# x0's rows read back by DMA from the dumped dense rows instead of turned on TensorE

**Profiler page.** How to read it: one execution, slowest core, us unless ns; L and a number is a source line. 1 busy time by engine, 2 the same in 40 slices (tenths; PEclk the granted TensorE clock), 3 DMA queues, 4 the chain that set the end, 5 groups by cost and what they waited for, 6 DMA issues and landing times.

```text
span 1671.8 us, 23407 instructions
## 1 busy us (share of the span) xinstructions
PE 1582.0 (95%) x6840; PEld 685.9 (41%) x6840; DVE 1140.2 (68%) x992; ACT 705.0 (42%) x981; POOL 752.2 (45%) x631
## 2 busy tenths in 40 slices
PE   0689999999999999999999999899999997999998
PEld 0233333333333333333333333333333335787886
DVE  3167878677878787878787878687878784434432
ACT  1333444343444344434443434344444423545443
POOL 7637474547474747474656555646562010000000
PEclk9899999999999999999999999999999998999999
DMA  4568798778787878888888788788887772232231
GB/s 91 109 162 198 187 201 189 160 188 203 184 193 192 197 191 197 193 186 197 191 195 187 189 193 194 158 194 189 189 195 194 183 176 77 87 102 92 85 112 40
DMA packets 111802, 277.59 MB, mean 166 GB/s; under 512 B 26035, under 2 KB 46803, under 8 KB 111703
## 3 DMA queue, kind: packets, MB, share of 16 engines
q1 hardware_dynamic: 98456, 270.11, 64.7%
q0 software_dynamic: 13312, 7.06, 5.3%
HBM read 270.03 MB, written 7.04 MB: 166 GB/s over the span
## 4 chain that ended last, share of the span: by engine, by line
PE 90%; issue 3%; ACT 2%; DVE 2%; another core or an unknown queue 1%; DMA 1%; SPq 0%; POOL 0%; ACTq 0%; DVEq 0%
PE y L636 41%; PE xn L630 21%; PE bc L750 15%; PE bc L616 5%; PE bc L623 4%; PE bc L599 2%; ACT sq L806 1%; PE bc L608 1%; DVE hp L554 1%; DMA deep_t<-diag_b 1%; DVE xb L554 1%; DVE x_lo L563 0%; PE xn L767 0%; DVE h_lo L586 0%
## 5 line engine op out<-in xcount | busy, mean ns | idle before, releaser
L554 DVE TENSOR_TENSOR hp<-bc,xk 128x1024 f32<-128x1024 f32 x384 | 449.8, 1219 | 294.9 <-PE bc L616 252.5
L554 DVE TENSOR_TENSOR xb<-xb,xk 128x1024 f32<-128x1024 f32 x448 | 577.5, 1347 | 25.5 <-issue 25.5
L443 POOL DMA_INDIRECT emb<-table,idx_stage x416 | 485.9, 1168 | 144.0 <-issue 129.1
L636 PE MATMUL y<-xb,w2s 128*64 128x512 f32 x1792 | 426.0, 602 | 0.3 <-ACT r L816 0.3
L630 PE MATMUL xn<-sq,w1s 128*128 128x512 f32 x768 | 369.8, 618 | 8.8 <-ACT sq L806 5.6
L636 PE MATMUL y<-hp,w2s 128*64 128x512 f32 x1536 | 370.0, 603 | 0.0
L806 ACT ACTIVATE sq<-bc 128x1024 f32<-128x1024 f32 x192 | 182.8, 1025 | 291.9 <-PE bc L623 269.2
L810 ACT ACTIVATE xk<-xn,bias 64x512 f32<-64x512 f32 x128 | 87.4, 683 | 386.1 <-PE xn L630 332.6
L458 POOL TENSOR_TENSOR r<-r 128x512 f32<-128x512 f32 x96 | 148.6, 1548 | 170.8 <-ACT r L816 118.9
L630 PEld LDWEIGHTS xn<-sq,w1s 128*128 128x128 f32 x768 | 138.4, 193 | 190.7 <-issue 175.3
L636 PEld LDWEIGHTS y<-xb,w2s 128*64 128x64 f32 x1792 | 117.8, 137 | 216.9 <-issue 198.6
(11 more groups left out here) (63 smaller groups left out, 1057.5 us busy)
## 6 DMA issues: line engine op xcount, KB each, us to landing
xb<-x_rows SPq DMA_DIRECT2D x896, 256.0 KB
w_raw<-W SPq DMA_DIRECT2D x32, 448.0 KB, 3.3
w_raw<-W SPq DMA_DIRECT2D x16, 512.0 KB, 3.3
emb<-table,idx_stage POOLq DMA_INDIRECT x416
x_rows<-deep_t SPq DMA_DIRECT2D x16, 384.0 KB
w_raw<-W SPq DMA_DIRECT2D x8, 256.0 KB, 2.7
hp<-select SPq DMA_DIRECT2D x2, 512.0 KB, 4.4
x_rows<-deep_t SPq DMA_DIRECT2D x16, 45.0 KB
```

The source lines that it names most:

```text
L443: nc.gpsimd.indirect_dma_start(out=emb[:, m, :], out_offset=None, in_=table, in_offset=bass.IndirectOffsetOnAxis(ap=idx_stage[:, m:m + 1], ...
L554: nc.vector.tensor_tensor(product(n)[:, :], x[:, :], xk[sl % 2][:, :], ALU.mult).then_inc(multiplied, 1)
L636: last = nc.tensor.matmul(y2[H * c:H * c + H, :], w2s[:, ORDER[n], :], src[:, c * CHUNK:(c + 1) * CHUNK], start=(n == 0), stop=(n == PAIRS ...
```

**Timings so far.**

| What | Value |
|---|---|
| time, median of 3 runs | 1659.2 us (1659.12 to 1661.25) |
| the profiled execution: its time, its span | 1673.59 us, 1671.8 us |
| granted TensorE clock, mean, share of full speed | 0.988 |
| TensorE busy | 1582.0 us, 95% |
| VectorE busy | 1140.2 us, 68% |
| GpSimd busy | 752.2 us, 45% |
| ScalarE busy | 705.0 us, 42% |
| DMA queue of SyncE | 98456 packets, 270.11 MB, 64.7% of 16 engines |
| a weight load of 256 KB, from issue to landing | 2.7 us |
| chain that ended last | TensorE 90%, issue 3%, ScalarE 2%, VectorE 2%, DMA 1% |

**Task.**

```python
emb = tables[feat_idx, sparse]                       # 2048 x 26 x 32
linear_out = lin_sparse_w[feat_idx, sparse].sum(-1) + dense @ lin_dense_w
x0 = xk = emb
for w, bb in ((conv1_w, conv1_b), (conv2_w, conv2_b)):
    hp = jnp.einsum('bhd,bmd->bhmd', xk, x0).reshape(-1, h * M, E)
    xn = jax.nn.sigmoid(jnp.einsum('oi,bid->bod', w, hp) + bb[None, :, None])
    xk = xn[:, :half]; res.append(xn[:, half:])
deep_x = jnp.concatenate([emb.reshape(-1, M * E), dense], axis=-1)
h1 = tanh(deep_x @ W1 + b1); h2 = tanh(h1 @ W2 + b2); h3 = tanh(h2 @ W3 + b3)
```

**Patch.**

`turn_x0`, `make_high`, `make_low`, `halves` and `idr` are gone. Each step's x0 rows are loaded from `x0_rows` twice, to even and to odd partitions, by 4 DMAs into one of two buffers; ScalarE writes a rounded copy and one times a column of 0 and -1, and GpSimd adds the two to `x0t` (the low part with its sign turned, which the matrix's -1 undoes). The dense rows are turned in three parts in step 1 instead of two in step 2. The order of a step's work, the pairs by TensorE and by DMA and the order of the gathers change. Each DMA copy's second field lands on partitions 32 to 95 and its first on the rest, in 3 DMAs instead of 2. The start turns the dense rows first and reads x0 back from their dump.

```diff
+QUARTER = P // 4
+PAIR_ROWS = ((1, slice(QUARTER, 3 * QUARTER)), (0, slice(0, QUARTER)), (0, slice(3 * QUARTER, P)))
...
-ORDER = [3, 10, 4, 0, 7, 11, 5, 1, 8, 2, 9, 12, 6]
-BY_PE = (3, 4, 7, 8, 9, 10)
+ORDER = [0, 1, 2, 3, 8, 4, 5, 9, 6, 7, 10, 11, 12]
+BY_PE = (3, 4, 6, 7, 9, 10)
...
     ("fill", (("K", 0), ("K", 1), ("K", 2))),
-    ("of_last", (9, 10, 11, 12)),
-    ("fill", (("T", 0), ("D", 0), ("D", 1))),
+    ("of_last", (8, 9, 10, 11, 12)),
+    ("fill", (("D", 0), ("D", 1), ("D", 2))),
+    ("fill", (3, 4)),
     ("first", 0),
-    ("fill", (3, 4)),
     ("of_this", (0, 1, 2)),
+    ("fill", (6, 7)),
     ("first", 1),
-    ("fill", (7, 8)),
-    ("of_this", (3, 4)),
     ("fill", (9, 10)),
-    ("of_this", (5, 6, 7, 8)),
+    ("of_this", (3, 4, 5, 6, 7)),
 )
-SL_DEEP = 2
-DEEP_PARTS = range(0, 4), range(4, KD)
+SL_DEEP = 1
+DEEP_PARTS = range(0, 3), range(3, 5), range(5, KD)
...
-AHEAD = 6, 14, 20
+AHEAD = 6, 15, 23
...
+            def load_rows(t, sl):
+                for c in range(2):
+                    first = sl * STEP_D + c * Q
+                    rows = x0_rows[bass.ds(t, 1), :, :].rearrange("t (m e) b -> (t m) e b", e=ROW)
+                    src = rows[:, first:first + Q, :].rearrange("m d b -> m (d b)")
+                    for half in range(2):
+                        start = H * c + half
+                        sp.dma_start(x0_raw[sl % 2][start:start + 2 * M:2, :], src).then_inc(x0_loaded[sl % 2], 16)
+
             def spread_by_dma(t, sl, i):
-                for f in range(2):
+                for f, parts in PAIR_ROWS:
...
-                    sp.dma_start(xb[i][H * f:H * f + H, :], row.to_broadcast([H, COLS])).then_inc(spread[i], 16)
+                    sp.dma_start(xb[i][parts, :], row.to_broadcast([parts.stop - parts.start, COLS])).then_inc(spread[i], 16)
...
-                    if sl == SL_DEEP + 1 and ahead > 0:
-                        dump(t + 1)
                     for i, n in enumerate(BY_DMA):
                         if not (is_first and sl == 0):
                             sp.wait_ge(contracted, contracted_by(s - 1, n))
                             hold()
                         spread_by_dma(t, sl, i)
-                if ahead > 0:
-                    await_dump(t + 1)
+                    if sl == SL_DEEP + 1 and ahead > 0:
+                        await_dump(t + 1)
+                    if sl < 2 or ahead > 0:
+                        sp.wait_ge(x0t_made, s + 1)
+                        hold()
+                        load_rows(t + (sl + 2) // STEPS, (sl + 2) % STEPS)
+                    if sl == SL_DEEP and ahead > 0:
+                        dump(t + 1)
...
+            def make_x0t(s, sl):
+                pool.wait_ge(x0_rounded, s + 1)
+                nc.gpsimd.tensor_tensor(x0t[sl][:, :], x0_high[:, :], x0_less[:, :], ALU.add).then_inc(x0t_made, 1)
...
+            def round_x0(t, sl, is_first=False):
+                s = t * STEPS + sl
+                act.wait_ge(x0_loaded[sl % 2], (t * (STEPS // 2) + (sl // 2 + 1)) * (16 * ROW_LOADS))
+                if not is_first:
+                    act.wait_ge(x0t_made, s)
+                nc.scalar.activation(x0_high[:, :], x0_raw[sl % 2][:, :], ACT.Copy)
+                nc.scalar.activation(x0_less[:, :], x0_raw[sl % 2][:, :], ACT.Copy, scale=low_of[:, :]).then_inc(x0_rounded, 1)
...
                             read_xn((sl + 1) % 2, (sl + 1) % STEPS, what)
-                            if what == 1 and sl == 1 and ahead > 0:
-                                make_high(t + 1)
+                            if what == 0 and (sl < 2 or ahead > 0):
+                                round_x0(t + (sl + 2) // STEPS, (sl + 2) % STEPS)
```

More of the change, by code:

```diff
@@ L33, with second_of_pair @@
 GROUPS = B // CHUNK
+QUARTER = P // 4
+PAIR_ROWS = ((1, slice(QUARTER, 3 * QUARTER)), (0, slice(0, QUARTER)), (0, slice(3 * QUARTER, P)))
+def second_of_pair(p):
+    return int(QUARTER <= p < 3 * QUARTER)
 ACCS = [(0, m) for m in range(F1N // P)] + [(1, m) for m in range(F2N // P)] + [(2, m) for m in range(F3N // P)]
@@ L38 @@
 assert len(ACCS) % 2 == 0
-PER_GROUP = 14
-PART = 16
-ORDER = [3, 10, 4, 0, 7, 11, 5, 1, 8, 2, 9, 12, 6]
-BY_PE = (3, 4, 7, 8, 9, 10)
+PER_GROUP = 16
+ORDER = [0, 1, 2, 3, 8, 4, 5, 9, 6, 7, 10, 11, 12]
+BY_PE = (3, 4, 6, 7, 9, 10)
 assert sorted(ORDER) == list(range(PAIRS))
@@ L79, in step_fills @@
         fills = [use for use in fills if not is_k(use)]
-    if ahead == 0 and sl >= STEPS - 2:
-        fills = [use for use in fills if not is_t(use)]
     if ahead == 0 or sl != SL_DEEP:
@@ L88, in is_k @@
     return isinstance(use, tuple) and use[0] == "K"
-def is_t(use):
-    return isinstance(use, tuple) and use[0] == "T"
 def is_d(use):
@@ L123 @@
 assert TILE_FILLS % SLOTS == 0 and PRO_FILLS % SLOTS == 0
-AHEAD = 6, 14, 20
+AHEAD = 6, 15, 23
 assert AHEAD[-1] <= M
+ROW_LOADS = 4
 def feature_pairs():
@@ L143, in build @@
 def build(nc, table, sparse, dense_t, lin_dense, pair_a, pair_b, diag_a, diag_b, w2rows, conv1_b, conv2_b,
-          cin_w, scalars, W1, b1, W2, b2, W3, b3, deep_w, select, ident_f, out):
+          cin_w, scalars, W1, b1, W2, b2, W3, b3, deep_w, select, low_rows, ident_f, out):
     with ExitStack() as ctx:
@@ L195, in build @@
         idx_stage = sc("idx_stage", [P, M], I32)
-        emb = sc("emb", [P, 2 * PER_GROUP, ROW])
-        halves = sc("halves", [P, D, 2, 2, PART], F32R)
-        idr = sc("idr", [P, P], F32R)
+        emb = sc("emb", [P, M, ROW])
+        low_of = sc("low_of", [P, 1])
+        x0_raw = [sc(f"x0_raw{i}", [P, CHUNK]) for i in range(2)]
+        x0_high = sc("x0_high", [P, CHUNK], F32R)
+        x0_less = sc("x0_less", [P, CHUNK])
         sel = sc("sel", [P, NU, P], F32R)
@@ L227, in build @@
         idx_loaded = sem("idx_loaded")
+        ident_loaded = sem("ident_loaded")
         sel_loaded = sem("sel_loaded")
@@ L243, in build @@
         gathered = sem("gathered")
-        high_made = sem("high_made")
-        low_made = sem("low_made")
         lin_done = sem("lin_done")
-        x0t_copied = sem("x0t_copied")
+        x0_loaded = [sem(f"x0_loaded{i}") for i in range(2)]
+        x0_rounded = sem("x0_rounded")
+        x0t_made = sem("x0t_made")
         deep_copied = sem("deep_copied")
@@ L299, in build @@
         GATHERED = 16 * M
+        DEEP_N = len(DEEP_PARTS)
         FOLDS = 2
         SUMS = STEPS - 1 + FOLDS
[L304 to L308, removed]
         def over_tiles(eng, tile):
@@ L334, in build @@
         block = ctx.enter_context(nc.Block())
-        SEL_LOADED, W1_LOADED, W2_LOADED, DEEP_LOADED, END_LOADED = 48, 80, 48, 64, 112
+        IDENT_LOADED, SEL_LOADED, W1_LOADED, W2_LOADED, DEEP_LOADED, END_LOADED = 32, 32, 80, 48, 64, 112
         @block.sync
@@ L340, in _ @@
             sp.dma_start(raw_idx, sparse.rearrange("(t p) m -> p t m", p=P)).then_inc(idx_loaded, 16)
-            sp.dma_start(idf[:, :], ident_f).then_inc(sel_loaded, 16)
+            sp.dma_start(idf[:, :], ident_f).then_inc(ident_loaded, 16)
+            sp.dma_start(low_of[:, :], low_rows).then_inc(ident_loaded, 16)
             for i in range(2):
@@ L372, in dump @@
             def dump(t):
-                sp.wait_ge(deep_copied, t * 2 + 2)
+                sp.wait_ge(deep_copied, t * DEEP_N + DEEP_N)
                 hold()
@@ L400, in tile @@
                         spread_by_dma(t, sl, i)
-                if ahead > 0:
-                    await_dump(t + 1)
+                    if sl == SL_DEEP + 1 and ahead > 0:
[6 more added lines that the diff above has]
+                        dump(t + 1)
             dump(0)
             await_dump(0)
+            sp.wait_ge(pads_cleared, 2)
+            for sl in range(2):
+                load_rows(0, sl)
             over_tiles(sp, tile)
@@ L428, in _ @@
             nc.gpsimd.iota(field_base, [[0, TILES], [V, M]], base=0, channel_multiplier=0).then_inc(iota_done, 1)
-            nc.gpsimd.memset(halves[:, :, :, :, :].bitcast(F32), 0.0).then_inc(pads_cleared, 1)
-            nc.gpsimd.memset(emb[:, M:2 * PER_GROUP, :], 0.0).then_inc(pads_cleared, 1)
+            for x in x0_raw:
+                nc.gpsimd.memset(x[:, :], 0.0).then_inc(pads_cleared, 1)
             def hold():
@@ L467, in _ @@
             gather(range(M))
-            make_low(0)
             def free_emb(t, dense_turned):
@@ L472, in free_emb, with next_x0t @@
                 pool.wait_ge(lin_done, t + 1)
-                pool.wait_ge(low_made, t * 2 + 2)
                 stage(t + 1)
-            free_emb(0, 3)
+            for sl in range(2):
+                make_x0t(sl, sl)
+            free_emb(0, DEEP_N)
             gather(range(AHEAD[2]))
             def tile(t, is_first, ahead):
+                def next_x0t(sl):
+                    s = t * STEPS + sl
+                    if sl >= 2:
+                        pool.wait_ge(filled, filled_by(t, sl - 2, BY_PE[-1], ahead))
+                    elif not is_first:
```

(78 more changed lines are left out.)

**After the run.** The edit cost 4.9% of the run time.

The changed kernel took 1740.8 us (median of 9 runs, 1732.59 to 1747.86) against 1659.67 us: a ratio of 1.0487, 95% interval 1.0462 to 1.0512. It is slower by 81 us. The two profiled spans, 1671.8 and 1732.5 us, lie only 61 us apart: in the profiled execution of before two tiles took 87.7 and 89.0 us, where its others behind the first took 80.6 to 81.2.

A forecast was written before the change was run, and what follows sets the result against it. The prediction took TensorE to set the time in the tile loop, with slack on the other engines. Sum: 1659.2 - 31 (turns) + 13 (PSUM waits) + 6 (start) = 1647 us, range 1630 to 1672.

The forecast's parts named there:

- the turns leave TensorE: TensorE's queue in the tile loop: turning x0, 0.50 us, goes from 62 of the 64 steps, 31 us less.
- the turns of the dense rows, taking all three PSUM slots, would wait for ScalarE's copies: Directly ahead of the fills of products 3 and 4: 0.9 us of waiting in each of 15 tiles, 13 us back.
- the start would be 6 us later: Before the first squares: x0 goes through DRAM, two transfers and longer ScalarE and GpSimd work, less removed work, 6 us later.
- the DMA engines would go from 0.84 to about 0.90 busy: DMA engines in the loop: the read-back adds 4 loads a step, about 6% more bytes, 0.84 to roughly 0.90 busy.
- some 12 us into a step of 19.5, early enough: x0's read-back loads, queued behind the copies: expected to land some 12 us into a 19.5 us step, early enough.
- ScalarE and GpSimd have room: ScalarE and GpSimd were said to have room; no time was added to the sum for it.
- The prediction's way to the other side: x0's rows land late, ScalarE and GpSimd pass it on, each step's first fill 1 us late: 62 us more, some 1709.

**Why the prediction was wrong.**

The forecast was 1647 us, faster; the kernel took 1740.8. The main cause: x0's rows now come back through a chain of engines that each take their work in order, SyncE's loads, ScalarE's rounding, GpSimd's add, and they come late in a step. GpSimd starts its gathers and sums only behind the add, and is then late with the sum of `r1` (the first layer's results), for which ScalarE and TensorE wait once a tile: 4.66 us of standing and 1.7 us more for contractions at the lower clock in a fourth step of 25.79 us, where a plain step takes 19.34. The number that shows it: with the loads left out of the loop, so that every step works on the rows loaded at the start, and one more row in `r1`, so that nothing waits for that sum, the kernel took 1658.7 us, 0.9991 of before; with only the loads left out 1694.3, with only the row 1712.4. No single link is the cause, for each hides the next: the sum put ahead of the gathers, where the kernel before had it, gave 1731.2 us, the add moved to VectorE 1731.1, the copies put back to two parts 1733.0, and these last two together 1691.1. The loads kept but moved ahead of three of the seven copies gave 1705.5. No run that reads x0 back in the loop was faster than before.

Point by point:

- That the turns leave TensorE was right: a plain step fell from 19.95 to 19.34 us, 0.6 us where 0.5 was put.
- That the turns of the dense rows, taking all three PSUM slots, would wait for ScalarE's copies was right in kind, 0.53 us a tile instead of 0.9.
- That the start would be 6 us later was nearly right for the first contraction (63.2 instead of 57.6), but the second step opened only 3.4 us later, and on another path than the one that was argued: x0's third add stood behind 26 gathers.
- That the DMA engines would go from 0.84 to about 0.90 busy was wrong. They went to 0.70, since the copies in three parts lowered the share: with two parts alone put back it was 0.83 at 190 GB/s.
- The step that failed is that the rows read back would land "some 12 us into a step of 19.5, early enough", since "ScalarE and GpSimd have room"; the sum had no term for it. Room was read from a share of busy time, and of the whole execution: GpSimd's 45% there was already 60% in a stretch of the loop before (47.88 of the 80 us from 680 to 760). The rows were ready at 14 to 16 us into a step, as their loads stand behind all of the step's copies on SyncE; rounding and add end at about 17 to 19 us, and GpSimd's in-order queue then has 14 us of gathers and 3 us of sums to do before ScalarE, 8.7 us into the next step, wants the row of `r1`.
- The prediction's way to the other side, late rows passed on by ScalarE and GpSimd, had the right mechanism and the wrong place: it put 1 us at each step's first fill, 62 us; what came was some 6.4 us in the fourth step of a tile.

The nine gathers took 14 us, and some 3 of these come from four that took 1.44 to 1.97 us instead of 0.94. In the trace a gather takes up to 1.97 us while VectorE multiplies copies, both operands in SBUF (those at 660.55 and 662.83, under products of the copies from 658.22 to 663.98), and 0.94 us while it multiplies from PSUM; a few under products of the copies take 0.94 us too (639.94). The Trainium skill, GPSIMD Engine Reference, Specifications, says that GpSimd shares its SBUF interfaces with VectorE, with contention when VectorE has two SBUF inputs; the trace agrees with that, up to 1.97 against 0.94 us. The kernel before has such long gathers as well (the mean of all is 1168 ns there and 1219 after), so they add to the wait and are not what the change brought.

What stays open: how the 1.7% that remain with two-part copies and the add on VectorE divide, what part the bare number of issues on SyncE has, and whether the new order of pairs and steps costs anything by itself.

**What to carry to other kernels.**

An engine that is idle for much of the time has room only if its work can be done when it is there to do. Before an operation that can start only late in a step goes into an in-order queue, list what stands behind it in that queue and who waits for that, and by when; do the same for the queue that issues the transfer which it waits for. And where two queues can each hold the step, undoing one alone can show little: undo both.

**What the runs showed of the hardware that was not expected.**

- The same copies in three DMAs, each pair's second field in the middle 64 partitions and its first on the outer quarters, kept the DMA engines 0.70 busy at 194 GB/s; in two DMAs, each to one half of the partitions, 0.83 at 190 GB/s, with all else the same. Whether the number of DMAs or their partitions does it wasn't separated.
- With 25 issues a step on SyncE the queue that loads instructions moved 78 packets and 0.64 MB, where it moved 15 and 0.12 MB before; with 18 issues or without the loads it was 17 and 0.14 MB. Whether SyncE's longer loop is loaded again as it runs, and what that would cost, no run shows.
